# A transformer layer on 8 cores: residual add, x2 store and next x load emitted after the next tile's K projection

### What does this kernel compute?

```python
x = x + attn(layernorm(x))        # 16 local heads, window 256; 8 latent heads
x = x + ffn(layernorm(x))         # 3 blocks of 2 quantised linears with LoRA
# attn
Q, K, V = x @ wq, x @ wk, x @ wv
local = window_attention(Q, K, V)                 # causal, 256 wide
GQ = x @ wgq
GK, GV = pool(x @ wgk), pool(x @ wgv)             # means over 32 rows
rem = softmax(GQ @ GK.T / 8, causal) @ GV @ r_out_w
out = sigmoid(Q . gate_local) * local + sigmoid(Q . gate_remote) * rem
return out @ w_out
```

### What was edited?

The transposes of the output projection, the residual add and the x2 store become a function that is called once the next tile's K, GQ and pooling evacuations have been emitted (after the last tile: at once). The x load of tile t+1, which waits for the add of tile t-1, is emitted behind it. SyncE's order of instructions stays as it was.

```diff
         emit_ln1_xf(0)
+        pend_tail = [None]
 
         for ti in range(min(B * NT, DBG_A_TILES)):
...
-            if ti + 1 < B * NT:
-                b2, T2 = divmod(ti + 1, NT)
-                p2 = (ti + 1) % 2
-
-                @block.gpsimd
-                def _(g, b2=b2, T2=T2, p2=p2, ti=ti):
-                    if ti >= 1:
-                        g.wait_ge(ve.h, ve_after_xuse[ti - 1])
-                    I(dx[p2], g.dma_start(
-                        V(o_xt + p2 * NCH * TILE, NCH * TILE).rearrange(
-                            "p (tc f) -> p tc f", tc=QC),
-                        x_in[b2, T2 * TILE:(T2 + 1) * TILE, :].rearrange(
-                            "(tc p) f -> p tc f", p=128)), 16)
...
             kg_evac = ve.n
             kg_evac_d[ti] = kg_evac
 
+            if pend_tail[0] is not None:
+                pend_tail[0]()
+                pend_tail[0] = None
+
+            if ti + 1 < B * NT:
+                b2, T2 = divmod(ti + 1, NT)
+                p2 = (ti + 1) % 2
+
+                @block.gpsimd
+                def _(g, b2=b2, T2=T2, p2=p2, ti=ti):
+                    if ti >= 1:
+                        g.wait_ge(ve.h, ve_after_xuse[ti - 1])
+                    I(dx[p2], g.dma_start(
+                        V(o_xt + p2 * NCH * TILE, NCH * TILE).rearrange(
+                            "p (tc f) -> p tc f", tc=QC),
+                        x_in[b2, T2 * TILE:(T2 + 1) * TILE, :].rearrange(
+                            "(tc p) f -> p tc f", p=128)), 16)
...
             aof_done = ve.n
             aof_done_d[ti] = aof_done
 
+            def emit_tail_store(par=par, ti=ti, xtv=xtv, b=b, q0=q0,
+                                aof_done=aof_done):
+                @block.sync
+                def _(sy):
+                    sy.wait_ge(ve.h, aof_done)
+                    trbatch(sy, par, [
+                        (V(o_x2st + qc * 1024, 1024).rearrange("p (c f) -> p c f", c=NCH),
+                         V(o_aoF + qc * 1024, 1024)) for qc in range(QC)])
+                aotm_done = dtr[par].n
+
+                @block.vector
+                def _(v):
+                    v.wait_ge(dtr[par].h, aotm_done)
+                    for qc in range(QC):
+                        v.tensor_tensor(V(o_x2st + qc * 1024, 1024),
+                                        xtv[:, qc * 1024:(qc + 1) * 1024],
+                                        V(o_x2st + qc * 1024, 1024), op=ALU.add)
+                        v.drain()
+                    I(ve, v.drain())
+                    ve_after_xuse[ti] = ve.n
+                x2_ready = ve.n
+
+                @block.sync
+                def _(sy):
+                    sy.wait_ge(ve.h, x2_ready)
+                    I(dx2s, sy.dma_start(
+                        x2_dram[b, q0:q0 + TILE, :].rearrange("(tc p) f -> p tc f", p=128),
+                        V(o_x2st, QC * 1024).rearrange("p (tc f) -> p tc f", tc=QC)), 16)
+
+            pend_tail[0] = emit_tail_store
+            if ti + 1 >= min(B * NT, DBG_A_TILES):
+                emit_tail_store()
+                pend_tail[0] = None
```

More of the change, by code:

```diff
@@ L573, in _ @@
             @block.vector
-            def _(v, T=T, par=par):
+            def _(v, T=T, par=par, ti=ti):
                 for oc in range(4):
```

### What did one profiled run look like?

One profiled execution on the slowest core, in us unless ns is written; L12 is line 12 of the kernel. 1 busy time (PEld: TensorE's weight loads), 2 busy tenths in 40 slices (PEclk: granted clock), 3 DMA queues, 4 the chain that ended last, 5 costly groups with the idle time before them and its releaser, 6 DMA issues.

```text
span 4202.6 us, 57528 instructions; the slowest of 8 cores (4177.3 to 4202.6 us)
## 1 busy us (share of the span) xinstructions
PE 2558.5 (61%) x20176; PEld 1611.5 (38%) x20176; DVE 1981.4 (47%) x3863; ACT 1010.3 (24%) x1729; POOL 77.0 (2%) x126
## 2 busy tenths in 40 slices
PE   0566666566666656666434766667475666757666
PEld 0344443344444334444302434434243443434333
DVE  1445544445554445455324544445455444545444
ACT  0222233322223332223373212212121221212121
POOL 1000000000000000000020000000000000000000
PEclk9776666677766667676556868768797887879787
DMA  9021111111111111111231010010101000010201
GB/s 135 13 34 26 34 27 26 29 29 29 31 33 33 19 29 29 29 31 29 30 105 49 1 51 1 25 27 1 51 1 51 1 26 26 5 47 1 51 1 31
DMA packets 259705, 128.18 MB, mean 31 GB/s; under 512 B 229232, under 2 KB 233504, under 8 KB 259424
## 3 DMA queue, kind: packets, MB, share of 16 engines
q1 hardware_dynamic: 228864, 79.72, 9.4%
q0 software_dynamic: 30560, 44.79, 5.7%
HBM read 61.99 MB, written 25.17 MB: 21 GB/s over the span
## 4 chain that ended last, share of the span: by engine, by line
PE 40%; DVE 28%; ACT 10%; issue 9%; DMA 6%; DVEq 2%; another core or an unknown queue 2%; SPq 1%; ACTq 1%; POOL 0%; POOLq 0%
PE psA L1249 7%; PE psB L1417 5%; DMA arena<-arena 4%; PE psA L1417 4%; ACT arena L789 3%; PE psA L767 3%; PE psA L384 2%; DVE arena L1360 2%; DVE arena L1354 2%; DVE arena L1326 2%; DVE arena L801 2%; PE psC L1221 2%; DVE arena L1271 2%; PE psA L1255 2%
## 5 line engine op out<-in xcount | busy, mean ns | idle before, releaser
L1249 PE MATMUL psA<-arena,wbig 128*128 128x256 bf16 x3072 | 456.3, 298 | 26.0 <-DVEq L1274 25.9
L767 PE MATMUL psA<-arena 64*128 64x256 bf16 x960 | 251.0, 391 | 169.6 <-ACT arena L789 167.7
L1249 PEld LDWEIGHTS psA<-arena,wbig 128*128 128x128 bf16 x3072 | 292.2, 105 | 138.1 <-issue 56.8
L801 DVE TENSOR_TENSOR arena<-arena,mlocS 128x512 bf16<-128x512 bf16 x480 | 204.0, 425 | 228.1 <-ACT arena L789 203.7
L1334 ACT ACT_TABLE_LOAD x48 | 61.6, 1283 | 1011.2 <-DVEq L1327 1011.2
L1271 DVE TENSOR_SCALAR arena<-psA,biasS 128x256 bf16<-128x256 f32 x384 | 185.7, 484 | 237.3 <-PE psA L1255 191.1
L789 ACT ACTIVATE arena<-psA 128x512 bf16<-128x512 f32 x480 | 262.0, 595 | 58.8 <-PE psA L767 55.7
L1417 PE MATMUL psA<-arena,wbig 128*128 128x256 bf16 x1536 | 223.9, 294 | 0.0
L384 PE MATMUL psA<-wbig,arena 128*128 128x512 bf16 x512 | 140.9, 439 | 127.0 <-DMA arena<-arena 121.0
L1417 PE MATMUL psB<-arena,wbig 128*128 128x256 bf16 x1536 | 206.1, 279 | 0.0
L540 ACT ACT_TABLE_LOAD x16 | 20.5, 1283 | 761.5 <-PE psC L488 761.5
(11 more groups left out here) (166 smaller groups left out, 4279.9 us busy)
## 6 DMA issues: line engine op xcount, KB each, us to landing
y<-arena SPq DMA_DIRECT2D x16, 1024.0 KB, 4.3
arena<-qT POOLq DMA_DIRECT2D x48, 256.0 KB, 2.6
arena<-x_in POOLq DMA_DIRECT2D x16, 512.0 KB, 7.6
x2scr<-arena SPq DMA_DIRECT2D x16, 512.0 KB, 3.5
arena<-x2scr POOLq DMA_DIRECT2D x16, 512.0 KB, 6.1
arena<-arena SPq DMA_TRANSPOSE x224, 3.2
wbig<-wq POOLq DMA_DIRECT2D x1, 2048.0 KB, 18.2
wbig<-wk POOLq DMA_DIRECT2D x1, 2048.0 KB, 30.5
```

Source lines behind the costliest of these rows:

```text
L767: mm = t.matmul(reg[:, hh * 256:(hh + 1) * 256], ar_t.ap()[0:64, o_KR + h * 2 * W + sl * W + koff: o_KR + h * 2 * W + sl * W + koff + 128] ...
L801: v.tensor_tensor(dst.rearrange("p (g q) -> p g q", g=2), dst.rearrange("p (g q) -> p g q", g=2), mkv, op=ALU.mult)
L1249: t.matmul(reg, wTv(i0, c, oc * 128, 128), V(hin_o + c * TILE, TILE), start=(c == 0), stop=False)
```

### What were the times without the change?

| | before |
|---|---|
| time, median of 3 | 4190.74 us (4188.82 to 4251.59) |
| profiled execution: its own time | 4204.1 us |
| profiled execution: span of its slowest core | 4202.6 us |
| TensorE busy | 2558.5 us (61%) |
| VectorE busy | 1981.4 us (47%) |
| ScalarE busy | 1010.3 us (24%) |
| mean granted TensorE clock, slowest core | 0.744 |
| chain that ended last | PE 40%, DVE 28%, ACT 10%, issue 9%, DMA 6% |
| median time from issue to landing: x load, pooled V copy | 7.5 us, 1.6 us |

### What was predicted before the run?

The chain of waits through VectorE at 15 attention seams was taken as the bound: 5.0 less 1.9 is 3.1 us a seam, 47 us in all, lowered to 40 us for the clock. Forecast 4150 us, range 4115 to 4195.

### Faster or slower?

The kernel now needs 1.3% less time.

The changed kernel takes 4151.8 us (median of 9 runs, 4129.21 to 4210.11) against 4192.32 us before (median of 10 runs). In some executions of either kernel a few cores show a lower granted clock for part of the span and the time is longer, so the ratio leaves the slow ones out. It is 0.9867 to the kernel before, with a 95% interval of 0.9846 to 0.9888: 56 us less, within 2%. The four shortest runs of the changed kernel took 4129.2 to 4134.1 us, the shortest of the kernel before 4188.8 us.

The account below looks back on a forecast made before the run.

Parts of the forecast that it names:

- The main cause: At the 15 attention-tile seams, VectorE waits 4.77 us for transposes and adds for 1.47 us before evacuating K.
- The stretch from K to the pooled projections: At each seam, VectorE can start K at about 1119.4 instead of 1124.42, moving the stretch 5.0 us forward.
- The adds, 1.7 us: Residual adds with drains, moved to where VectorE waits 0.8 us for pooled K and 1.24 us before V copies; expected hidden.
- The small copy that puts the pooled V rows in place: On the GpSimd queue, issued about 4 us after the x load; would land some 1.9 us late if it queues.
- Closer packing of TensorE's work: Granted clock averages 0.744; packing TensorE's work closer may give some gain back, so 40 us instead of 47 us.
- The feared way to slower: V copy waits for full x load, 7.5 us, and clock falls: about 4225 us; slower by over 2% has chance 0.03.

Follow-up runs that it names:

- second profile: The changed kernel, unaltered, run again on the same chip as the three variants: ratio 0.9862 to the kernel before, median 4157.81 us.

### Why was the prediction right?

The forecast was 4150 us, in a range of 4115 to 4195 us; 4151.8 us was measured, and the ratio to the kernel before, 0.9867, stands for 56 us where 40 us were forecast. The main cause is the one it named: VectorE works through its program in order, and at the end of each attention tile it waited 5 us for two DMA transposes and then added the residual, while finished K products lay in PSUM (the memory that matmuls write to) and TensorE had run out of free regions to write to. The change lets VectorE evacuate K first. With the wait alone put back, and the x load, the store and the adds left at their new places, the ratio to the kernel before was 1.0003 (0.9964 to 1.0043), and the attention half, which the change had shortened by 62 us, was 6 us shorter than before.

Point by point:

- The stretch from K to the pooled projections moves 5.0 us forward. Measured 5.07 us (26.30 to 21.23, mean of 15 seams and eight cores). The first evacuation now starts 1.15 us behind the first K matmul instead of 6.20 us in the tile that was read. Right.
- The adds, 1.7 us, hide behind the pooled projections. From the pooled K matmul to the evacuation of pooled V it is 4.55 us before and 4.58 us after. Right.
- The small copy that puts the pooled V rows in place lands 1.9 us late behind the x load. The mechanism was right and the size was off: 0.85 us. The x load was taken at 7.5 us and about 4 us ahead, from the kernel before; in the changed one it lands after 6.5 us and is issued 4.4 us ahead, so only 2.1 us of it lie beyond the copy's issue, and the copy lands after 2.3 us instead of 1.6 us. With the x load issued behind the copy instead, each copy landed after 1.6 to 1.8 us, and the lowest time fell from 4126.1 to 4116.3 us. The Trainium skill, in "DMA: Bandwidth & Descriptors", section "Two DMAs through the same engine are not ordered", says that descriptors of one queue of one DMA engine start in order; the copy's landing behind the x load's in every tile on all eight cores, by 0.19 us in the median, agrees.
- Closer packing of TensorE's work lowers its clock and gives some of the gain back; 7 us were set aside for it. In the attention half little came back: the granted clock from 150 to 2000 us was 0.69 before and 0.68 after on core 0, latent scores to the next V matmuls took 62.86 us before and 62.81 us after, V to K 25.30 and 25.42 us, the latter 2 us in 15 tiles (6 us in a second profile of the same kernel, 25.69 us). In the FFN half of the profile core 0 needed 2079.8 us and core 7 2112.4 us at a lower clock. Cores of the kernel before also differ so in that half (2079.9 us on core 0, 2097.6 us on core 4), and nothing shows that the change is its cause.
- The feared way to slower was a V copy that waits for the whole x load and lands 7.5 us late. It did land only behind the whole load, in every tile, but most of the load was over when the copy was issued: the copy's slowest landing on any core was 4.6 us, 3.0 us more than alone. Nor did the clock fall enough to cost the gain.

So the forecast gain was too small by two terms of one sign: the copy was priced 1.0 us a tile too high (16 us in all), and the 7 us for the clock were not lost in the attention half of the first profile. With the measured terms the sum is 5.07 less 0.85, or 4.2 us a tile and 63 us in all, and the attention half did end 62.1 us earlier (55.0 us in the second profile). From 4192 us that gives 4129 us, which is what the lowest runs show (4129.2 us; from lowest to lowest it is 60 us). That the median came out within 2 us of the forecast is luck: four of the nine runs took 4129.2 to 4134.1 us, four took 4191.8 to 4210.1 us, and the profiled execution, which is the median itself, took 4151.8 us with cores at a lower clock in the FFN half, which the 7 us were not set aside for and which nothing ties to the change.

What two variants add: the parts of the gain can't be priced one by one and summed. The wait hidden, with the adds between the evacuations of K and GQ, won 2.54 us up to the pooled K; the adds moved with the wait left in place won 1.05 us; together they won 5.07 us. A delay of VectorE in front of GQ keeps TensorE from two of the GQ blocks; in the tile that was read it stood still for 3.98 us, the granted clock went from 1.0 to 0.50, and 16 GQ matmuls took 3.57 us, where the changed kernel had a gap of 2.28 us and 2.55 us for the 16. Such a delay costs more than itself.

### What carries over to other kernels?

Where an in-order engine waits for a DMA round trip at the end of a tile and the next tile's products already lie ready, emit the wait and what hangs on it behind the next work of that engine; price the gain as the distance between the products' readiness and their first use by that engine (5.0 us here, and 5.07 us came), not as the wait plus the moved work (5.1 and 1.7 us). Put it where the engine would wait for something else anyway: 1.7 us of adds were free in a gap of waits for the pooled projections and cost 2.5 us ahead of four evacuations. Then look at what moved along: a large load whose release depends on that step can end up just ahead of a small, urgent DMA on the same queue, and exchanging the two is one more win.

### What did the runs show of the hardware?

The time in which the 512 KB x load lands depends on its place, in medians over all cores: 7.1 us at the seam, where the transposes had just landed and the K matmuls were running, and 6.5 us behind the pooling, in both cases 0.46 us after the issue of the 512 KB x2 store and with that store still under way. Issued behind the V copy it took 5.3 us; there the store had landed at least 0.56 us before the load was issued. No run separates the store from the other causes. An 8 KB copy issued 4.4 us behind that load took 2.4 us (up to 4.6 us, and up to 5.0 us in the second profile of the same kernel), where alone it took 1.6 to 1.8 us in every tile.

TensorE's granted clock in these seams followed what it had just done: 1.00 (2.4 GHz) over 7 us of unbroken K matmuls, and 0.50 (1.2 GHz) over the 16 matmuls behind a standstill of 3.98 us.
